# A decoder block with expert routing: the gathers of the later experts issued between the scatters

## What was changed

GpSimd issues the gathers of experts 0 to 2 in one run. Those of expert e + 3 follow the two scatters of expert e, for e from 0 to 4. The copy of the last expert's token numbers (`own_row`) follows the last gather, as before. Buffers, sizes and the order on all other engines are the same.

```diff
+    GATHER_AHEAD = 3
...
-            for s in range(NT):
-                if s % (2 * PAIR) == 0:
-                    wait_moved(pool, ("idx", s // (2 * PAIR)))
-                pool.indirect_dma_start(
-                    XG[:, s, :], None, routed,
-                    bass.IndirectOffsetOnAxis(ap=idx[:, s:s + 1].bitcast(U32), axis=0)).then_inc(gathered[s // 2] if s else first_rows_in, 16)
-            pool.tensor_copy(own_row[:], idx[:, NT - 2:NT]).then_inc(rows_ready, 1)
+            def gather(e):
+                if e % PAIR == 0:
+                    wait_moved(pool, ("idx", e // PAIR))
+                for s in (2 * e, 2 * e + 1):
+                    pool.indirect_dma_start(
+                        XG[:, s, :], None, routed,
+                        bass.IndirectOffsetOnAxis(ap=idx[:, s:s + 1].bitcast(U32), axis=0)).then_inc(gathered[s // 2] if s else first_rows_in, 16)
+
+            for e in range(GATHER_AHEAD):
+                gather(e)
 
             for e in range(E - 1):
                 if e:
...
                     pool.indirect_dma_start(
                         summed, bass.IndirectOffsetOnAxis(ap=idx[:, 2 * e + h:2 * e + h + 1].bitcast(U32), axis=0),
                         OUT[:, (2 * e + h) % 4, :], None, compute_op=ALU.add).then_inc(scattered[e], 16)
+                if e + GATHER_AHEAD < E:
+                    gather(e + GATHER_AHEAD)
+                if e + GATHER_AHEAD == E - 1:
+                    pool.tensor_copy(own_row[:], idx[:, NT - 2:NT]).then_inc(rows_ready, 1)
```

## The computation

```python
def _L0_ffn_ref(x, Wr, br, W_up, b_up, W_down, b_down):
    B, S, H = (4, 512, 256)
    E = 8
    GS = 2
    ...
    xf = x.reshape(n_tok, h)
    logits = xf @ Wr + br
    Sm = jax.nn.softmax(logits, axis=-1)
    G_t, idx_t = jax.lax.top_k(Sm.T, k)
    G = G_t.T
    idx = idx_t.T
    tokens = xf[idx]
    ...
    mid = jax.nn.silu(jnp.einsum('keh,ehf->kef', tokens, Wu) + bu)
    out = jnp.einsum('kef,efh->keh', mid, W_down) + b_down
    y = jnp.zeros_like(xf).at[idx].add(G[..., None] * out)
    return y.reshape(b, s, h)
```

## Where the time went without the edit

| | before |
|---|---|
| time, median of 3 | 306.68 us (306.39 to 308.2) |
| profiled execution: time / span | 307.85 us / 306.0 us |
| TensorE matmuls busy | 252.1 us (82%) |
| VectorE busy | 194.9 us (64%) |
| ScalarE busy | 155.0 us (51%) |
| GpSimd busy | 144.2 us (47%) |
| granted TensorE clock, mean | 0.908 |
| gathers (line 858) | 16, 16.8 us busy |
| scatters (line 868) | 14, 21.7 us busy |

### Profiler output for the unedited kernel

One profiled execution on the slowest core, in us unless ns is written; L12 is line 12 of the kernel. 1 busy time (PEld: TensorE's weight loads), 2 busy tenths in 40 slices (PEclk: granted clock), 3 DMA queues, 4 the chain that ended last, 5 costly groups with the idle time before them and its releaser, 6 DMA issues.

```text
span 306.0 us, 5187 instructions
## 1 busy us (share of the span) xinstructions
PE 252.1 (82%) x1699; PEld 205.1 (67%) x1699; DVE 194.9 (64%) x590; ACT 155.0 (51%) x325; POOL 144.2 (47%) x212
## 2 busy tenths in 40 slices
PE   7989999899988999999996111477499999999790
PEld 3754557566555879989894011246499999999790
DVE  2744467278967468848776887841437866775484
ACT  3743302625497356465324677113247978875124
POOL 6806923715344301555577975077372143444033
PEclk9999999999999799999999555558699999999996
DMA  6960021017092826469000498133045744522727
GB/s 189 299 122 12 2 65 41 0 43 163 11 210 66 186 48 144 115 166 298 3 1 3 137 401 277 51 91 108 17 90 158 204 84 94 131 30 27 188 111 269
DMA packets 33403, 35.59 MB, mean 116 GB/s; under 512 B 10338, under 2 KB 25698, under 8 KB 33122
## 3 DMA queue, kind: packets, MB, share of 16 engines
q1 hardware_dynamic: 30002, 31.16, 35.9%
q0 software_dynamic: 2784, 4.00, 7.7%
q10 hardware_dynamic: 592, 0.12, 0.2%
HBM read 18.16 MB, written 8.19 MB: 86 GB/s over the span
## 4 chain that ended last, share of the span: by engine, by line
PE 57%; DVE 15%; ACT 10%; DMA 6%; issue 6%; POOL 3%; another core or an unknown queue 1%; SPq 1%; DVEq 0%; POOLq 0%; ACTq 0%
PE bank L1178 12%; PE bank L1415 8%; PE bank L1626 6%; PE bank L1366 4%; DVE junk L1977 3%; PE bank L1264 3%; PE bank L1335 2%; PE bank L1402 2%; DMA Y<-summed_rows 2%; ACT bank L1122 2%; DMA X<-in_x 2%; PE bank L1349 2%; PE bank L1378 1%; POOL rstd L795 1%; PE bank L1273 1%
## 5 line engine op out<-in xcount | busy, mean ns | idle before, releaser
L794 POOL TENSOR_SCALAR var_eps<-mean_var 128x1 f32<-128x1 f32 (+2 forms) x37 | 8.4, 228 | 76.1 <-DVE mean_var L1821 75.5
L868 POOL DMA_INDIRECT summed_rows<-OUT,idx x14 | 21.7, 1550 | 36.0 <-DVE OUT L2095 33.4
L1415 PEld LDWEIGHTS bank<-VB,PT 128*128 128x128 f32 x256 | 33.0, 194 | 1.6
L1415 PE MATMUL bank<-VB,PT 128*128 128x34 f32 x256 | 31.4, 270 | 0.0
L1178 PE MATMUL bank<-FTH,WUH 128*128 128x256 f32 x94 | 28.4, 302 | 2.6 <-DVE idx L2071 2.6
L1122 ACT ACTIVATE bank<-bank,b_up_c 128x256 f32<-128x256 f32 (+1 forms) x48 | 19.5, 447 | 18.4 <-PE bank L1178 14.1
L1178 PE MATMUL bank<-FTH,WUL 128*128 128x256 f32 x94 | 27.6, 293 | 0.1
L1178 PE MATMUL bank<-FTL,WUH 128*128 128x256 f32 x94 | 27.6, 293 | 0.0
L1828 DVE TENSOR_REDUCE NMF<-bank 128x8 f32<-128x512 f32 x32 | 21.7, 680 | 8.1 <-PE bank L1378 8.0
L858 POOL DMA_INDIRECT XG<-routed_rows,idx x16 | 16.8, 1048 | 20.2 <-DVE idx L2071 15.9
L2105 DVE TENSOR_TENSOR ML<-bank,MH 128x512 fp32r<-128x512 f32 x16 | 11.0, 687 | 21.2 <-ACT MH L1128 14.9
(11 more groups left out here) (339 smaller groups left out, 745.3 us busy)
## 6 DMA issues: line engine op xcount, KB each, us to landing
WDR<-in_L_ffn_W_down SPq DMA_DIRECT2D x8, 640.0 KB
QS<-QH SPq DMA_DIRECT2D x32, 128.0 KB, 3.0
WUR<-in_L_ffn_W_up SPq DMA_DIRECT2D x4, 682.0 KB, 4.9
routed_rows<-X SPq DMA_DIRECT2D x2, 1056.0 KB, 10.0
X<-in_x SPq DMA_DIRECT2D x4, 512.0 KB, 5.0
QS<-QL SPq DMA_DIRECT2D x16, 128.0 KB, 3.0
summed_rows<-X SPq DMA_DIRECT2D x2, 1024.0 KB, 6.0
Y<-summed_rows SPq DMA_DIRECT2D x8, 256.0 KB, 5.7
```

The costliest lines, as they stand in the source:

```text
L868: pool.indirect_dma_start(summed, bass.IndirectOffsetOnAxis(ap=idx[:, 2 * e + h:2 * e + h + 1].bitcast(U32), axis=0), OUT[:, (2 * e + h) % ...
L1415: last = pe.matmul(o[:, j * 34:(j + 1) * 34], PT[m % 2][:, j, s * P:(s + 1) * P], VB[:, m // 2, j].rearrange("p h d -> p (h d)"), start=Tr ...
```

## Forecast, written ahead of the run

TensorE's fixed order of matmuls was taken to set the time, with GpSimd's gathers off that path unless their transfers delay somebody. 306.7 us less 4.7 us gain plus 3.6 us cost gave 305.6 us, range 301.5 to 310.5.

## On the chip

Run time went up by 0.8%.

The changed kernel takes 309.26 us (median of 18 executions) where the kernel before, timed beside it, takes 306.54 us: a ratio of 1.008 (95% interval 1.0061 to 1.0098), slower by about 2.5 us. A few executions of either kernel run some 2 to 3% longer at a lower clock, and the ratios leave them out.

What follows compares the result with a forecast made beforehand.

Steps and rivals of the forecast that it cites:

- a gain of 4.7 us: Start of the expert phase: 2.9 us of standstill go, plus 1.8 us of half speed if the clock holds.
- a cost of 3.6 us: TensorE's waits for late gathered rows of experts 5 and 7, near 1.8 us each; experts 3, 4 and 6 about in time.
- landing takes 2.8 us more: Expert 5's rows: gathers end at 251.05 us, rows land at 253.9 us, 1.5 us after TensorE's transpose at 252.31 us.
- near 1.8 us with loaded queues, and expert 7 stands the same way: TensorE's transposes for experts 5 and 7: rows 1.5 us late, near 1.8 us with loaded queues, for each expert.
- Experts 3, 4 and 6 come about in time.: Late gathers behind scatters: the rows of these three experts reach TensorE about in time, with no cost set down.
- 2.9 us of standstill go.: ScalarE's 2.92 us standstill until 215.65 us goes, as early gather traffic ends near 208 us, not 213.5 us.
- If the clock holds, 1.8 us.: After TensorE's restart at 218.89 us, clock granted at 0.50: about half of 3.5 us at half speed goes, 1.8 us.
- The engines' instructions come late behind the gathers' traffic.: Reading of 214 to 215 us, no engine working, DMA 0.49 busy: early gathers' traffic delays the engines' instructions.
- The way to the other side: Standstill not caused by gathers, or only moves; five late gathers each cost TensorE about 1.5 us: 313 us; slower by over 1%: 0.26.

## Afterwards

### Why the prediction was wrong

The prediction gave 305.6 us, 1 us faster, from a gain of 4.7 us and a cost of 3.6 us. The kernel became slower: 309.26 against 306.54 us, ratio 1.008 (1.0061 to 1.0098). The total was inside the stated range; the direction was wrong, since the cost was sized at half.

**Main cause.** TensorE waits for gathered rows that GpSimd now issues too late, behind the scatters. It waited 1.10 us for expert 3, 3.34 us for expert 5 and 1.02 us for expert 7, 5.5 us in all, and the 3.34 us wait cost another 1.5 us of work at half clock (four transposes and twelve matmuls took 1.09 and 2.48 us, not 0.60 and 1.43 us). These 7.0 us outweigh a gain of 5.0 us. With four experts gathered ahead instead of three, and nothing else changed, no late gather was waited for and the kernel took 303.37 us, 0.9844 of the kernel before (0.9799 to 0.989), where three ahead gave 1.008 (1.0061 to 1.0098). With three ahead but the two gathers in front of the scatters, the waits for rows fell from 6.1 to 2.2 us and the ratio to 0.9984 (0.9962 to 1.0005).

**The step that failed: the landing of the late rows ("landing takes 2.8 us more", "near 1.8 us with loaded queues, and expert 7 stands the same way").** The prediction had expert 5's and expert 7's rows 1.8 us late each. For expert 5 GpSimd's part was forecast well: done 1.26 us ahead of the moment when TensorE wants the rows, against about 0.9 us measured (246.28 us, and TensorE idle from 247.2 us). The landing was not. The 2.77 us of an unloaded landing in the kernel before run from the start of the gather instruction (199.98 us), and the prediction added them to its end, which counts 0.95 us twice; rightly added, an unloaded landing makes the rows 0.6 us late and not 1.5 us. The 0.3 us set down for loaded queues was the larger error: from the instruction's start the rows of expert 5 took 4.80 us, 2.0 us more than unloaded, while the weight load issued at 244.57 us kept the DMA engines full (share 1.00, 276 GB/s). The wait was 3.34 us. And the idle time was priced only as itself, without the half clock behind it, 1.5 us. Expert 7 had no such load beside it, its rows landed in 2.81 us and TensorE waited 1.02 us for them, less than forecast.

**"Experts 3, 4 and 6 come about in time."** True of 4 and 6. Expert 3 was waited for by 1.10 us: its rows too landed beside a weight load, issued at 225.65 us, 4.79 us behind the start of their gather. With it the forecast of 3.6 us falls short by 3.4 us. My estimate from these rows, with 2.0 us less for the landings of experts 3 and 5 and no half clock, is a loss of 2.3 us in place of 7.0 us. So the order and the load make the loss together, and the load's part rests on the traces alone, as no run moved it.

**"2.9 us of standstill go."** In the kernel before, ScalarE stood for 2.92 us behind the early gathers, ahead of its copy of expert 1's rows. That this goes was right, and the size too small. TensorE's restart came 4.9 us earlier when counted from the first gather (15.6 and not 20.5 us), as ScalarE had been late once more in that stretch: its operation at 211.29 us was for matmuls that ended at 209.45 us. In the changed kernel the same operation starts at once.

**"If the clock holds, 1.8 us."** This was the half speed behind the standstill, expected to go in part. It didn't. TensorE still pauses for 2.50 us ahead of its restart at 212.71 us, and its matmuls there start every 0.21 us, as before. From the restart to expert 0's output it took 5.85 us, before 6.0 us. The two errors on the gain cancelled by luck: 5.0 us measured, 4.7 us forecast.

**"The engines' instructions come late behind the gathers' traffic."** That the early gathers hold up the others is shown; that it is by the bytes they move is refuted. The copy of expert 1's rows came later as the run of gathers was made longer, 11.7, 13.0, 15.7 and 17.4 us behind the first gather with six, eight, ten and twelve of them; ten and twelve gave 0.9897 (0.9854 to 0.9939) and 0.999 (0.9959 to 1.0021) of the time before, where eight had given 0.9844 (0.9799 to 0.989). Four spare gathers added to those eight brought the kernel back to 0.9993 (0.9971 to 1.0015) with rows of 1056 B, and to 0.998 (0.9961 to 0.9999) with rows of 32 B, when the queue moved 3 to 4 GB/s. Whether the number of rows or GpSimd's issuing counts, and whether instructions, or the signals between the engines, come late, stays open: no packet of an instruction queue lies between 211 and 215 us in the kernel before.

**The way to the other side** was named as a standstill not caused by the gathers or merely moved, with every late gather costing 1.5 us: 313 us. The standstill did go and didn't move. It was one wait of 3.34 us with its clock that turned the sum, not five even ones.

### What to carry to other kernels

When a fetch moves behind other work of its issuing engine, count back from the first instruction that needs it: the issue of all that stands ahead, its own issue, and a landing time taken from a stretch with the load that will be there (here 4.8 us from the start of the gather instruction beside a weight load, and 2.8 us without one). Add the landing at the point from which it was measured. If that sum lies within a microsecond or two of the need, go one stage further ahead; here one expert more turned 1.008 into 0.984. A long run of indirect gathers on GpSimd is not free for the engines beside it even when it is off their path: keep it as short as the later consumers allow, and test with spare gathers of tiny rows whether the bytes count. When fetches and stores share one engine with waits between rounds, swapping their order can move the loss and not remove it.

### What the runs showed of the hardware

- Ten or twelve back-to-back indirect gathers, 1.25 us apart, hold up ScalarE, and with twelve VectorE too. In the kernel before, one operation of ScalarE started 1.8 us behind the matmuls that it waits for. ScalarE stood for 4.19 us with ten, and for 3.47 and then 2.26 us with twelve; with twelve its second wait ended 2.2 to 2.4 us behind the last gather instruction. With six no such wait was seen. Twelve of which four fetched rows of 32 B did it as well as with rows of 1056 B.
- The rows of a gather landed 2.8 us behind the start of its instruction without other traffic than GpSimd's, and 4.8 us behind it beside a weight load of 640 KB (experts 7, 3 and 5 of the changed kernel).
- Issuing is slower when gathers alternate with scatters: the first gather behind a scatter took 1.02 to 1.09 us, and the scatters 1.59 us on average; in the kernel before, gathers within their run took 0.95 us and scatters 1.55 us on average. One second gather took 1.57 us.
- TensorE idle for 3.34 us came back with its clock granted at 0.52; idle for 1.02 to 1.10 us it came back at 1.00.
